# The start of an attention and expert layer: value projections in four quarters, GpSimd's part moved to VectorE, idle matmuls redistributed

## The diff under test

- Values: the sixteen matmuls of the value projection run with the column quarter `n` outside and the row group `c` inside, then the four bias matmuls. All wait for the second batch's queries. The copies out of PSUM are dealt out anew: batch 0 to ScalarE, batch 1 half to VectorE, half to ScalarE.
- GpSimd no longer casts the high parts into `first_parts` (VectorE does, `first_high`) and no longer subtracts the low parts of the first batch (VectorE does, behind the last stack of queries). It still rounds the selectors.
- Selectors have 128 rows for keys and for queries apart (zeros elsewhere), six tables in place of four, and are loaded into `xres`.
- Stores to DRAM: the high parts first, the bound between, then the low parts.
- `WARM`: 11 idle matmuls at the start (8 before), 6 new behind the first queries, 5 new behind the keys, 5 behind the second query stack (4 ahead of the gate before), 4 ahead of the scores (6 before), none behind them (10 before).

```diff
-LENGTH_BANK, GATE_BANK = 2, 6
-WARM = 8, 4, 8, 10, 14, 14, 26, 20, 3, 6, 10
+LENGTH_BANK, GATE_BANK = 2, 2
+WARM = 11, 5, 8, 10, 14, 14, 26, 20, 3, 4, 0, 6, 5
...
             queries(0)
             queries(1)
+            keep_warm(WARM[11], 3)
...
-            def values(b):
-                for c in range(2 * b, 2 * b + 2):
-                    rows = slice(LAT * c, LAT * (c + 1))
-                    one = slice(LAT * c, LAT * c + 1)
-                    for n in range(4):
-                        pe.matmul(PS[:, q_bank[c], n * P:(n + 1) * P], lat_s[rows, n * P:(n + 1) * P], wv_s[rows, :],
-                                  start=(n == 0), stop=False)
-                    mm = pe.matmul(PS[:, q_bank[c], :], cst[one, C_ONE:C_ONE + P],
-                                   bv_s[one, :].unsqueeze(1).broadcast_to([1, 4, D]), start=False, stop=True)
-                mm.then_inc(s["v_ps"], 1)
...
+            pe.wait_ge(s["q_sq_ready"], 1)
+            keep_warm(WARM[12], 0)
             pe.wait_ge(s["wv_in"], 16)
             pe.wait_ge(s["bv_in"], 16)
             pe.wait_ge(s["consts_in"], 16)
-            pe.wait_ge(s["q_sq_ready"], 1)
-            values(0)
             pe.wait_ge(s["q_f_ready"], 1)
-            values(1)
+            for n in range(4):
+                for c in range(4):
+                    rows = slice(LAT * c, LAT * (c + 1))
+                    pe.matmul(PS[:, q_bank[c], n * P:(n + 1) * P], lat_s[rows, n * P:(n + 1) * P], wv_s[rows, :],
+                              start=(n == 0), stop=False)
+            for c in range(4):
+                one = slice(LAT * c, LAT * c + 1)
+                mm = pe.matmul(PS[:, q_bank[c], :], cst[one, C_ONE:C_ONE + P],
+                               bv_s[one, :].unsqueeze(1).broadcast_to([1, 4, D]), start=False, stop=True)
+            mm.then_inc(s["v_ps"], 1)
...
-                    mm = select(4 * c + pair, S_PART + pair, slice(HL_KH, P), first_parts, cols, True, True)
+                    mm = select(4 * c + pair, S_KEYS + pair, slice(0, P), first_parts, cols, True, True)
...
-            pe.wait_ge(s["v1_ready"], 2)
-            keep_warm(WARM[1], 7)
+            pe.wait_ge(s["bound_ready"], 1)
             pe.wait_ge(s["gate_ready"], 1)
...
-            pe.wait_ge(s["bound_step"], 3)
+            pe.wait_ge(s["v1_ready"], 2)
             stacked_queries(1, 6)
+            keep_warm(WARM[1], 3)
...
+            act.wait_ge(s["v_ps"], 1)
...
+            values(0, 0, "v0_ready")
+            values(0, 1, "v0_ready")
             act.activation(k_f[1][:, :], two(4), ACT.Identity, bias=kbias[:, 1:2]).then_inc(s["k_f_ready"], 1)
-            act.wait_ge(s["v_ps"], 2)
...
+            values(1, 1, "v1_ready")
             act.preload_act_table(ACT.Exp)
...
+            def first_high(which):
+
+                part = HL_KH if which else HL_QH
+                dve.tensor_copy(first_parts[part:part + QUAD, :].bitcast(F32R), high[which][0:QUAD, :]
+                                ).then_inc(s["first_high"], 1)
...
             first_low(q_f[0], 0)
+            first_high(0)
...
             first_low(k_f[0], 1)
-            dve.wait_ge(s["v_ps"], 1)
-            for c in range(2):
-                dve.tensor_copy(v_s[:, 0, :, 4 * c:4 * c + 4, :, :].rearrange("p g n h d -> p n g (h d)"),
-                                PS[:, c, :].rearrange("p (n g hd) -> p n g hd", n=4, g=HGS)).then_inc(s["v0_ready"], 1)
+            first_high(1)
...
+            dve.wait_ge(s["v_ps"], 1)
+            values(0)
             dve.wait_ge(s["gate_ps"], 1)
...
+            dve.wait_ge(s["first_low"], 2)
+            low_part(q_f[0], 0, 0)
+            low_part(k_f[0], 1, 0)
...
-                pool.tensor_copy(first_parts[part:part + QUAD, :].bitcast(F32R), high[which][0:QUAD, :]
-                                 ).then_inc(s["first_high"], 1)
...
-                pool.tensor_tensor(f[:, :], f[:, :], high[which][:, :], ALU.subtract).then_inc(s[ready], 1)
```

More of the change, by code:

```diff
@@ L51 @@
 HL_QH, HL_QL, HL_KH, HL_KL = 0, 32, 64, 96
-S_PART, S_BOUND, NSEL = 0, 2, 4
+S_KEYS, S_QUERIES, S_BOUND, NSEL = 0, 2, 4, 6
 UNITS = BT * HPG
@@ L86, in constants @@
             head = 2 * pair + odd
-            for part, slots in ((HL_QH, (0, 2)), (HL_QL, (1, 3)), (HL_KH, (0, 3)), (HL_KL, (1, 2))):
+            for part, sel, slots in ((HL_QH, S_QUERIES, (0, 2)), (HL_QL, S_QUERIES, (1, 3)),
+                                     (HL_KH, S_KEYS, (0, 3)), (HL_KL, S_KEYS, (1, 2))):
                 for slot in slots:
                     for r in range(DH):
-                        c[part + head * DH + r, NCONST + (S_PART + pair) * P + first + slot * DH + r] = 1.0
+                        c[part + head * DH + r, NCONST + (sel + pair) * P + first + slot * DH + r] = 1.0
             c[head, NCONST + (S_BOUND + pair) * P + first + PROD] = 1.0
@@ L168, in build @@
             lat_s = sb("lat_s", [P, 512], F32, region)
-            sel_s, sel_r = sb("sel_s", [P, NSEL, P], F32, region), sb("sel_r", [P, NSEL, P], F32, region)
+            sel_r = sb("sel_r", [P, NSEL, P], F32, region)
             first_parts = sb("first_parts", [P, S], F32, region)
@@ L242, in _ @@
             sp.dma_start(cst[:, :], consts[:, 0:NCONST]).then_inc(s["consts_in"], 16)
-            sp.dma_start(sel_s[:, :, :], consts[:, NCONST:].rearrange("k (n p) -> k n p", n=NSEL)).then_inc(s["sel_in"], 16)
+            sp.dma_start(xres[:, 0:NSEL, :], consts[:, NCONST:].rearrange("k (n p) -> k n p", n=NSEL)).then_inc(s["sel_in"], 16)
             sp.wait_ge(s["zero_set"], 1)
@@ L247, in _, with store_queries, store_keys, store_second_batch @@
                          ).then_inc(s["zero_stored"], 16)
[L249 to L262, removed]
+            def store_queries(b, part_no):
+                sp.wait_ge(s["q_parts_ready"], NSPLIT * b + part_no + 1)
+                sp.dma_start(qparts_d[b * H:(b + 1) * H, part_no * DH:(part_no + 1) * DH, :],
+                             (high[0], q_f[b])[part_no][:, :]).then_inc(s["q_stored"], 16)
+            def store_keys(b, part_no):
+                sp.wait_ge(s["k_parts_ready"], NSPLIT * b + part_no + 1)
+                for slot in range(part_no, 3, NSPLIT):
+                    sp.dma_start(kparts_d[b * H:(b + 1) * H, slot * DH:(slot + 1) * DH, :],
+                                 (high[1], k_f[b])[part_no][:, :]).then_inc(s["k_stored"], 16)
+            def store_second_batch():
+                for store in (store_queries, store_keys):
+                    for part_no in range(NSPLIT):
+                        store(1, part_no)
             def of_heads(rows_d, group, odd):
@@ L301, in row_maxima @@
                 sp.wait_ge(s["pre_stored"], 16 * B * H)
-            store_queries(0)
-            store_keys(0)
+            store_queries(0, 0)
+            store_keys(0, 0)
+            sp.wait_ge(s["bound_ready"], 1)
+            for b in range(B):
+                sp.dma_start(shift_d[b * H:(b + 1) * H, 0, :], bound[b * QUAD:b * QUAD + H, :]).then_inc(s["bound_stored"], 16)
+            store_queries(0, 1)
+            store_keys(0, 1)
             sp.wait_ge(s["stack_set"], 2)
@@ L307, in _ @@
             load_queries(0, 1, stacks_in[1])
-            sp.wait_ge(s["bound_ready"], 1)
-            for b in range(B):
-                sp.dma_start(shift_d[b * H:(b + 1) * H, 0, :], bound[b * QUAD:b * QUAD + H, :]).then_inc(s["bound_stored"], 16)
             sp.wait_ge(s["k_stored"], 16 * 3)
@@ L319, in _ @@
             with sp.If_ne(over, 0):
-                store_queries(1)
-                store_keys(1)
+                store_second_batch()
                 sp.wait_ge(s["q_stored"], 16 * 2 * B)
@@ L333, in _ @@
             with sp.If_eq(over, 0):
-                store_queries(1)
-                store_keys(1)
+                store_second_batch()
                 sp.wait_ge(s["q_stored"], 16 * 2 * B)
                 sp.wait_ge(s["k_stored"], 16 * 3 * B)
+            sp.wait_ge(s["sel_rounded"], 1)
             sp.dma_start(xres[:, :, :], x.rearrange("(n p) d -> p n d", p=P)).then_inc(s["x_in"], 16)
@@ L497, in stacked_queries @@
                 for pair in range(HPG // 2):
-                    select(first_bank + pair, S_PART + pair, slice(0, HL_KH), first_parts, cols, True, False)
+                    select(first_bank + pair, S_QUERIES + pair, slice(0, P), first_parts, cols, True, False)
                 pe.wait_ge(s["bound_ready"], 1)
@@ L803, in _, with values @@
             act.activation(k_sq[:, 1, :], two(4), ACT.Square, bias=kbias[:, 1:2]).then_inc(s["k_sq_ready"], 1)
-            act.activation(k_f[1][:, :], two(4), ACT.Identity, bias=kbias[:, 1:2]).then_inc(s["k_f_ready"], 1)
-            act.wait_ge(s["v_ps"], 2)
-            for c in range(2):
-                act.activation(v_s[:, 1, :, 4 * c:4 * c + 4, :, :].rearrange("p g n h d -> p n g (h d)"),
-                               PS[:, 6 + c, :].rearrange("p (n g hd) -> p n g hd", n=4, g=HGS), ACT.Copy
```

(23 more changed lines are left out.)

## The program it belongs to

```python
q = (x @ Wq + bq).reshape(B, S, H, Dh)
latent = x @ Wl + bl
k = (latent @ Wk + bk).reshape(B, S, H, Dh)
v = (latent @ Wv + bv).reshape(B, S, H, Dh)
scores = jnp.einsum('bihd,bjhd->bhij', q, k) * SCALE
attn = jax.nn.softmax(scores, axis=-1)
out = jnp.einsum('bhij,bjhd->bihd', attn, v).reshape(B, S, D)
```

## Where the time went without the edit

| what | value |
|---|---|
| median of three runs | 461.72 us |
| the profiled execution: its time, its span | 463.98 us, 462.2 us |
| TensorE busy, share of the span | 397.4 us, 86% |
| ScalarE, VectorE, GpSimd busy | 296.3, 215.2, 105.8 us |
| TensorE's granted clock, 0 to 16 us | 1.00 |
| granted clock, 18 to 34 us | 0.50 |
| granted clock, 34 to 200 us | 1.00 |
| first score matmuls, first exps | 34.19 us, 34.95 us |
| chain that ended last, shares | PE 64%, issue 12%, ACT 9%, DVE 6%, DMA 5%, POOL 2% |

### Profiler output for the unedited kernel

One profiled execution on the slowest core, in us unless ns is written; L12 is line 12 of the kernel. 1 busy time (PEld: TensorE's weight loads), 2 busy tenths in 40 slices (PEclk: granted clock), 3 DMA queues, 4 the chain that ended last, 5 costly groups with the idle time before them and its releaser, 6 DMA issues.

```text
span 462.2 us, 6966 instructions
## 1 busy us (share of the span) xinstructions
PE 397.4 (86%) x2488; PEld 180.8 (39%) x2494; DVE 215.2 (47%) x432; ACT 296.3 (64%) x308; POOL 105.8 (23%) x104
## 2 busy tenths in 40 slices
PE   7999999999999999999999999995088799789400
PEld 2543232222232222222332323542034599789400
DVE  3861313441244124421468877689977122212063
ACT  2539999999999999999889988542000122212136
POOL 3700300000000000000012011023301777777602
PEclk9759999999999999999999999977579999989955
DMA  5586900679606420043400000000000168710063
GB/s 174 166 168 228 267 24 9 86 106 414 255 0 94 66 28 0 0 74 51 63 23 25 1 23 1 0 23 1 1 0 1 33 205 273 259 31 15 19 183 91
DMA packets 24149, 40.21 MB, mean 87 GB/s; under 512 B 4103, under 2 KB 17166, under 8 KB 24126
## 3 DMA queue, kind: packets, MB, share of 16 engines
q1 hardware_dynamic: 21250, 38.01, 31.3%
q0 software_dynamic: 2048, 1.72, 1.5%
q10 hardware_dynamic: 828, 0.20, 0.2%
HBM read 29.81 MB, written 11.01 MB: 88 GB/s over the span
## 4 chain that ended last, share of the span: by engine, by line
PE 64%; issue 12%; ACT 9%; DVE 6%; DMA 5%; POOL 2%; SPq 0%; POOLq 0%; ACTq 0%; DVEq 0%
PE PS L564 22%; PE PS L543 21%; ACT probs L831 7%; PE PS L728 4%; DMA xrow<-x_d,gidx 3%; PE PS L401 3%; PE PS L750 2%; PE PS L596 2%; DVE xres L1285 1%; PE PS L733 1%; PE PS L475 1%; POOL routed_d L1409 1%; PE PS L751 1%; POOL xrow L1403 1%; DMA xT_s<-in_xT 1%
## 5 line engine op out<-in xcount | busy, mean ns | idle before, releaser
L831 ACT ACTIVATE probs<-PS 128x1536 f32<-128x1536 f32 (+1 forms) x176 | 236.8, 1415 | 19.3 <-PE PS L543 17.2
L564 PE MATMUL PS<-probs,vst 128*32 128x512 f32 x1024 | 136.3, 605 | 0.2 <-ACT probs L831 0.2
L543 PE MATMUL PS<-qst,kst 34*128 34x512 f32 x512 | 122.0, 462 | 3.3 <-ACT probs L831 2.4
L543 PEld LDWEIGHTS PS<-qst,kst 34*128 34x128 f32 x512 | 50.0, 184 | 123.0 <-ACT probs L831 102.9
L1031 DVE LOAD_MASK_SELECT den<-PS x16 | 0.2, 14 | 127.1 <-PE PS L564 127.1
L894 ACT ACTIVATE sil<-PS 128x320 f32<-128x320 f32 (+1 forms) x32 | 11.9, 371 | 73.3 <-PE PS L728 70.6
L1033 DVE RECIPROCAL den<-den 128x512 f32<-128x512 f32 x16 | 53.6, 3353 | 0.5
L1350 POOL COPY vst<-v_s 128x256 f32<-128x256 f32 x8 | 3.2, 399 | 161.6 <-PE PS L564 135.1
L1403 POOL DMA_INDIRECT xrow<-x_d,gidx x32 | 31.0, 970 | 38.5 <-issue 37.3
L401 PE MATMUL PS<-zero 128*128 128x512 bf16 x117 | 37.2, 476 | 2.3 <-DVE zero L920 1.4
L564 PEld LDWEIGHTS PS<-probs,vst 128*32 128x32 f32 x1024 | 20.2, 108 | 47.4 <-issue 46.0
(11 more groups left out here) (217 smaller groups left out, 376.1 us busy)
## 6 DMA issues: line engine op xcount, KB each, us to landing
ring<-in_wgroups SPq DMA_DIRECT2D x16, 960.0 KB, 8.3
qst<-qparts_d SPq DMA_DIRECT2D x28, 128.0 KB
kst<-kparts_d SPq DMA_DIRECT2D x28, 128.0 KB
kparts_d<-k_high SPq DMA_DIRECT2D x4, 512.0 KB, 5.3
routed_d<-zero SPq DMA_DIRECT2D x8, 256.0 KB, 3.1
rt<-routed_d SPq DMA_DIRECT2D x8, 256.0 KB, 4.7
xT_s<-in_xT SPq DMA_DIRECT2D x2, 512.0 KB, 6.0
qparts_d<-q_high SPq DMA_DIRECT2D x2, 512.0 KB, 3.8
```

The lines of the kernel that those rows point to most:

```text
L543: mm = pe.matmul(PS[:, 3 * (g % 2) + k % GU, :], kst[u][rows, pair, c * P:(c + 1) * P].bitcast(F32R), qst[u][rows, pair, ih * QH:(ih + 1) ...
L564: mm = pe.matmul(PS[32 * hd:32 * hd + 32, 6 + u, :], vst[u][:, c, hd, :], probs[:, of % ERING, k % GU, :], start=(c == 0), stop=(c == BT - 1),
L831: act.activation(probs[:, g % ERING, 0:n, :], PS[:, 3 * (g % 2):3 * (g % 2) + n, :], ACT.Exp, scale=SCALE).then_inc(s["exp_done"], 1)
```

## Timing with the edit

The kernel now needs 27.0% more time.

The kernel after takes 587.16 us (median of four runs, 582.84 to 592.78), against 459.94 us for the kernel before on the same chip: a ratio of 1.2701 with a 95% interval of 1.2601 to 1.2801. It is 127 us slower. The profiled execution took 592.78 us, with a span of 590.9 us. Runs more than 1.5% above the fastest of their kernel, this profiled one among them, are left out of the ratio, so that it is not the quotient of the two medians.

A forecast was written before the change was run, and what follows sets the result against it. One chain through VectorE and TensorE sets the start of the attention loop, itself bound by TensorE. Gains of about 1.5, 2.5, 2 and 1 us sum to 7 us, giving 454.7 us, range 449 to 460.

The forecast's parts named there:

- what removing the idle matmuls is worth: Behind the first scores: the ten idle matmuls, 1.83 us and more, end about 1 us after the first exps; gain about 1 us.
- The strongest way to slower: Attention loop: without idle matmuls behind the scores, clock stays 0.50 through first dozen groups, costing 18 us; 473 us; slower chance 0.04.
- its 1.66 us: Attention loop: the forecast's time for one group, doubled if the clock stays at 0.50.
- The prelude's terms: Ahead of the attention loop, first 38 us: the gains by which the loop should begin earlier.
- GpSimd beside kbias: Prelude, VectorE: kbias lasts 2.31 us, as long as GpSimd's subtraction; with GpSimd out of the way about 2.2 us go.
- VectorE's added copy of the high part: Prelude, VectorE's queue: costs some 0.7 us, leaving the first term a gain of about 1.5 us.
- The value projections: Prelude, TensorE: neighbouring matmuls in different row groups can overlap; all take 2 to 3 us, not 5.2; gain about 2.5 us.
- Lengths, selections and the idle matmuls ahead of the scores: Prelude, TensorE: ran at half clock; halve if new idle matmuls hold it, though nine replace six; gain about 2 us.
- the forecast 7: Ahead of the loop: sum of the four terms' gains, 7 us; about 4 us if the clock stays low.

## Afterwards

### Why the prediction was wrong

**The main cause.** The ten idle matmuls behind the first scores kept TensorE at work while it waited for the first exps. Without them TensorE was busy about 2 of 4 us there, its granted clock dropped from 1.00 (2.4 GHz) to 0.50 (1.2 GHz) at 33.4 us, and the attention loop, whose own matmuls did not lift it, ran 331 us at the low level. With only those ten put back into the changed kernel, the time fell from 587.16 to 459.79 us; with only those ten taken out of the old kernel, it rose from about 462 to 589.77 us. An estimate agrees: 100 us of the loop hold 384 matmul records at 0.50 and 633 at 1.00, so 331 us did the work of about 201 us and lost about 130 us.

The fall in the empty wait is in three traces, each with TensorE busy 2.08 or 2.09 of 4 us: the kernel after (at 33.4 us), the same with ten more idle matmuls ahead of the scores (at 36.1 us; 589.43 us in all), and the same with twelve in the middle of each of the first three iterations (at 31.0 us; 485.53 us in all). The old kernel without its ten is another way to the same end: its clock was low before the scores already, and the loop did not lift it. Each of these runs but the kernel after was taken once. Why this loop keeps the level that it finds, and does not raise it, no run here tells; that stays open.

The Trainium skill, "TensorE: Matmul & The Clock Gate", section "What's actually happening", says that "the default state is throttled, and activity releases the throttle". The trace agrees on two levels, and on idle matmuls releasing the clock: with twelve of them in the middle of the loop it rose within their 3.76 us. In the loop it differs: from 100 to 200 us the records have TensorE active for 100.00 of 100 us at 0.50, and the throttle was not released. Here the measurement decides.

**The failing step: what removing the idle matmuls is worth.** The prediction counted the ten behind the scores as about 1 us of work in the way, a gain, and let the loop merely begin earlier. They were what carried the clock into the loop. Nor was the 1 us there. In the run without them in which the clock still read 1.00, the one with bursts in mid-loop, the first weighing began 4.26 us behind the first scores (25.84 and 30.10 us); with the ten put back it was 4.27 us (25.47 and 29.74 us). Only a gap of 0.37 us between ScalarE's first exps went.

The strongest way to slower that the prediction named was near the mark: a clock that stays at 0.50 through the first dozen groups, for a cost of 18 us (twelve times its 1.66 us are 19.9) and 473 us in all. The chance of any slowdown over 2% was put at 4%. In the kernel after the clock rose to 1.00 at the scores and then fell, and it returned only after about 331 us, more than three of the four iterations, when output projections had begun to run between the groups. What was far too small is the number of groups, and not the price of one. By estimate, since 100 us hold 44 exps at 0.50 and 73 at 1.00, a group took about 2.27 us in place of 1.37, so that a dozen would have cost some 11 us; but about 146 groups ran low. The page of the kernel before could not tell how long, since its loop ran at 1.00 throughout.

**The prelude's terms.** The prediction had the first scores begin some 7 us sooner, or about 4 if the clock stays low. In the kernel after the clock was low ahead of them, and they began 4.93 us sooner (29.26 against 34.19 us). Term by term:

- GpSimd beside kbias, a tiny instruction of VectorE that lasted as long as GpSimd's subtraction next to it. Kbias took 2.31 us before and 0.23 us after, a gain of 2.1 us where 2.2 were forecast. The Trainium skill, "SBUF — State Buffer", section "Terms", says that VectorE and GpSimd share a port pair held for a whole instruction, the loser blocking; the trace agrees, with 2.34 us for GpSimd's subtraction beside those 2.31 us.
- VectorE's added copy of the high part was put at 0.7 us. The keys' took 0.68 us, but the queries', beside GpSimd's rounding of the selectors, 1.20 us.
- The value projections were put at 2 to 3 us in place of 5.2 for their second half, and all of them took 2.0 us, 32 records in 1.17 us and then the biases.
- Not in the sum: with eleven idle matmuls at the start in place of eight, the first two query projections ran in 1.92 us in place of 3.75 us, and ScalarE began on the first queries 1.9 us sooner (8.13 against 10.04 us). The views read a clock of 1.00 there in both kernels, but the traces' records of the clock begin only with a rise, at about 10.1 us before and 6.1 us after. Ahead of it TensorE went at the pace of the low level: the eight idle matmuls at the start of the kernel before took 3.60 us, as eight at 0.50 took 3.62 us later in the kernel after. So the first projections before ran still low, and after no longer. That the three more matmuls did it was not tried by themselves.
- Lengths, selections and the idle matmuls ahead of the scores were to run at 1.00 in the likeliest case and gain 2 us. From the first lengths to the first scores it took 11.1 us before, 12.1 us in the kernel after, where the clock fell to 0.50 near 20 us, and 8.2 us with the ten idle matmuls put back, where the profiled run kept 1.00. The kernels are alike up to there: of the four traces with this prelude two fell near 20 us and two did not, and what decides it no run shows. The change does not secure this term; where it came, that was luck.

**Where the prelude's gain went.** With the ten idle matmuls put back into the changed kernel, the first scores stood 8.7 us sooner than before (25.47 against 34.19 us), more than the forecast 7, of which some 2 us are the earlier start that was in no term, and the last exps of the loop still ended 8.8 us sooner (277.70 against 286.46 us). The median gained only 1.9 us, which the interval does not tell from nothing. In the two profiled executions the first gather of the experts was 9.0 us sooner (347.73 against 356.75 us), but the last scatter only 4.4 us (432.41 against 436.80 us). The windows of the run with the idle matmuls back (stretch, length, busy us of PE, PEld, DVE, ACT and POOL with counts, PEclk, DMA share, GB/s) show the clock at the start and in the middle of the experts:

```profile
351.00:361.00 10.00, 8.73 (x43) 8.02 (x44) 1.51 (x5) 0.74 (x2) 7.56 (x9) 0.63 0.13 31
401.00:411.00 10.00, 10.00 (x60) 9.96 (x58) 1.04 (x3) 1.89 (x5) 7.56 (x9) 0.64 0.09 21
```

The kernel before had 0.93 and 1.00 in the stretches that answer to these, 9 us later:

```profile
360.00:370.00 10.00, 7.33 (x54) 6.59 (x55) 2.25 (x7) 1.48 (x4) 7.56 (x9) 0.93 0.14 33
410.00:420.00 10.00, 10.00 (x92) 10.00 (x92) 2.76 (x9) 2.99 (x8) 7.56 (x9) 1.00 0.09 21
```

So in this pair half of the gain went in the expert stage, beside a lower clock. Whether that holds for the other runs was not tried; it is one pair of executions.

### What to carry to other kernels

Idle matmuls in a wait are not only time spent: look at which level the clock has when the next long stretch begins, and whether that stretch has ever been seen to raise it by itself. A loop that runs at 1.00 in the profile shows only that it keeps that level. Before removing such matmuls, look at the wait they fill and try that removal alone, and don't count matmuls elsewhere as their substitute: here ten more ahead of the scores left the time at 589 us, ten behind them brought it to 460.

### What was not expected of the hardware

The same loop, instruction for instruction, kept either level for as long as it ran: 0.50 over 331 us with TensorE busy throughout in the records, and, in the changed kernel with twelve idle matmuls in the middle of each of the first three iterations, 1.00 from the first burst on (3.76 us, at 80 us). That run took 102 us less than the kernel after. A loop that was bound by TensorE and ScalarE together (99% and 97% busy from 100 to 200 us in the kernel before) became bound by TensorE alone, with ScalarE at 60%.
